# Deviations scale the W0 products of layer 0, weights queued first, two value accumulators, later jobs

**Profiler page.** One profiled execution on the slowest core, in us unless ns is written; L12 is line 12 of the kernel. 1 busy time (PEld: TensorE's weight loads), 2 busy tenths in 40 slices (PEclk: granted clock), 3 DMA queues, 4 the chain that ended last, 5 costly groups with the idle time before them and its releaser, 6 DMA issues.

```text
span 670.1 us, 9468 instructions; the slowest of 8 cores (662.9 to 670.1 us)
## 1 busy us (share of the span) xinstructions
PE 605.1 (90%) x3530; PEld 201.0 (30%) x3530; DVE 577.6 (86%) x866; ACT 419.5 (63%) x884; POOL 28.2 (4%) x22
## 2 busy tenths in 40 slices
PE   0569989998989989899997999999999999899994
PEld 0452223223222422243322333322233323222322
DVE  6149993997759579989988999999988899999986
ACT  2179997695368266764575985795765665356623
POOL 0300000000000000000000000000000007400001
PEclk9988997998889799889999999999999999899997
DMA  8948999999959903300000300000000000000000
GB/s 240 349 159 267 308 346 344 312 346 343 321 199 322 356 23 127 125 1 2 1 0 1 125 2 1 0 1 1 1 1 1 0 2 1 0 1 2 1 1 12
DMA packets 11621, 77.84 MB, mean 116 GB/s; under 512 B 2121, under 2 KB 2153, under 8 KB 2866
## 3 DMA queue, kind: packets, MB, share of 16 engines
q1 hardware_dynamic: 11124, 76.35, 34.1%
q10 hardware_dynamic: 446, 0.83, 0.4%
HBM read 76.88 MB, written 0.29 MB: 115 GB/s over the span
## 4 chain that ended last, share of the span: by engine, by line
PE 65%; DVE 21%; ACT 5%; issue 5%; DMA 3%; ACTq 0%; DVEq 0%
PE ps L1397 30%; PE ps L1404 15%; DVE T L815 9%; PE ps L1239 8%; DVE T L953 4%; PE ps L1247 4%; ACT pos L396 2%; DMA pw<-in_Pw 2%; DVE T0s L953 2%; PE ps L1436 2%; PE ps L1279 1%; DMA xs<-in_x 1%; PE ps L1280 1%; PE ps L1300 1%; ACT R L581 1%
## 5 line engine op out<-in xcount | busy, mean ns | idle before, releaser
L953 DVE SCALAR_TENSOR_TENSOR T<-R,th,M 128x512 f32<-128x512 f32 x336 | 234.1, 766 | 3.4 <-PE ps L1404 3.4
L815 DVE SCALAR_TENSOR_TENSOR T<-r,th,pos 128x1024 f32<-128x1024 f32 x128 | 159.1, 1278 | 27.3 <-PE ps L1247 23.2
L1397 PE MATMUL ps<-T,Ws 128*64 128x512 f32 x672 | 152.8, 600 | 0.1
L1239 PE MATMUL ps<-T,wh 128*64 128x512 f32 x512 | 130.8, 648 | 15.0 <-DVE T L815 7.9
L605 ACT ACTIVATE Ws<-h,bt 128x64 f32<-128x64 f32 x512 | 129.3, 335 | 20.8 <-PE ps L1404 10.6
L396 ACT ACTIVATE pos<-raw 128x2048 bf16<-128x2048 int32 x64 | 118.5, 1898 | 17.1 <-DVE T L815 17.1
L953 DVE SCALAR_TENSOR_TENSOR T0s<-R,th,M 128x512 f32<-128x512 f32 x176 | 119.7, 745 | 2.5 <-PE ps L1404 2.0
L1404 PE MATMUL ps<-T,bt 128*32 128x512 f32 x672 | 82.1, 609 | 5.3 <-DVE T L953 5.3
L1397 PE MATMUL ps<-T0s,Ws 128*64 128x512 f32 x352 | 82.4, 608 | 4.4 <-ACT A0s L501 3.2
L595 ACT ACTIVATE M<-Mt,onesF 128x512 bf16<-128x512 bf16 x64 | 46.2, 722 | 50.7 <-DVE T L953 34.8
L1397 PEld LDWEIGHTS ps<-T,Ws 128*64 128x64 f32 x672 | 46.1, 138 | 101.4 <-issue 98.1
(11 more groups left out here) (222 smaller groups left out, 336.6 us busy)
## 6 DMA issues: line engine op xcount, KB each, us to landing
raw<-in_adj SPq DMA_DIRECT2D x64, 1024.0 KB, 14.2
R<-row_scores SPq DMA_DIRECT2D x3, 2048.0 KB, 8.0
r<-layer_row_scores SPq DMA_DIRECT2D x3, 512.0 KB, 20.1
xs<-in_x SPq DMA_DIRECT2D x1, 1024.0 KB, 6.2
qkv<-in_qkv ACTq DMA_DIRECT2D x1, 390.0 KB
av<-in_a ACTq DMA_DIRECT2D x1, 256.0 KB
row_scores<-sT SPq DMA_DIRECT2D x1, 144.0 KB
pw<-in_Pw ACTq DMA_DIRECT2D x1, 128.0 KB
```

The source lines that it names most:

```text
L815: nc.vector.scalar_tensor_tensor(out=T0[:, num % TS, :], in0=r0[:, p % 2, :], scalar=th0[:, jt:jt + 1], in1=pos[:, (p * NG1 + jt // UJ) % ...
L953: p = nc.vector.scalar_tensor_tensor(out=T[u][:, h, :], in0=R[g % 2][:, h, :], scalar=th[:, jt, S * H + h:S * H + h + 1], in1=M[:, u, :], ...
L1239: last = nc.tensor.matmul(ps[F * e:F * e + F, half, :], W0e[:, jq * TG + e, :], moving(e, half), start=first, stop=last_jq)
L1397: last = nc.tensor.matmul(ps[p0:p0 + F, 3 * Q + hh // 2, :], Ws[:, u, h, :], T[u][:, h, :], start=(jt == j0), stop=(jt == j1 - 1))
```

**Timings so far.**

| what | value |
|---|---|
| median of 3 runs | 670.79 us (668.79 to 724.09) |
| profiled execution, its time | 672.02 us |
| its span, slowest core | 670.1 us (cores: 662.9 to 670.1) |
| TensorE busy | 605.1 us (90%) |
| VectorE busy | 577.6 us (86%) |
| ScalarE busy | 419.5 us (63%) |
| HBM read | 76.88 MB |
| first tile of layer 0 starts | 46.83 us |
| first tile of layer 1 starts | 279.9 us |

**Task.**

```python
h = max(layernorm(x), 0)
Wh = h @ W
e = leaky((Wh @ a_src)[:, None] + (Wh @ a_dst)[None, :], 0.2)      # layer 0, one head
p = softmax(where(adj > 0, e, -9e15), axis=1)
x = x + elu(p @ Wh)
h = max(layernorm(x), 0)
# layer 1, 8 heads: Q, K, V = h @ w + b; scores by the class clip(adj, 0, 7); adj < 0 counts as 0
x = x + (softmax(leaky(S1 + S2, 0.2), axis=1) @ Vh) @ Pw + Pb
```

**Change tried.**

- TensorE transposes the centred rows as soon as they are centred; ScalarE takes max(x, 0) while it copies them out; the reciprocal deviation multiplies the products with W0 instead, by VectorE for five blocks and by ScalarE for three. The four VectorE steps that scaled the rows are gone.
- The weights of layer 1 are queued by SyncE ahead of `adj` and no longer by ScalarE; the products of these weights are made after the row maximum instead of before the layer norm's transposes.
- All eight classification steps (`code`) are VectorE's; GpSimd did three of them.
- Odd passes accumulate the values in banks 3 and 4, even passes in 0 and 1; the row sums stay in bank 2, which is copied out first.
- In a pass, copying out, finishing, elu, the transposes and the scores of the pass before stand later; some ScalarE jobs stand between the two casts of a unit pair.
- The mean of h comes from a product on TensorE. The last four steps for the first table of layer 1 stand behind the last tile of layer 0.

```diff
+            sp.dma_start(qkv[:, :, :], QKV).then_inc(ld_w1, 16)
+            sp.dma_start(av[:, :, :, :], a1).then_inc(ld_w1, 16)
+            sp.dma_start(pw[:, :, :], Pw).then_inc(ld_w1, 16)
+            sp.dma_start(pb[:, :], Pb.partition_broadcast(P)).then_inc(ld_pb, 16)
...
                     if u - RS < 2 * NG1 and u % 2 == 0:
-                        coded, count = CODED[(u - RS) // 2]
-                        sp.wait_ge(coded, count)
+                        sp.wait_ge(code_v, (u - RS) // 2 + 1)
...
-            pool.wait_ge(ln_done, LN0)
-            for g in range(POOL_CODES):
-                pool.wait_ge(raw_ld[2 * g % RS], 16 * (2 * g // RS + 1))
-                classes(nc.gpsimd, g).then_inc(code_p, 1)
...
-            act.wait_ge(ld_x, 16)
-            act.dma_start(qkv[:, :, :], QKV).then_inc(ld_w1, 16)
-            act.dma_start(av[:, :, :, :], a1).then_inc(ld_w1, 16)
-            act.dma_start(pw[:, :, :], Pw).then_inc(ld_w1, 16)
-            act.dma_start(pb[:, :], Pb.partition_broadcast(P)).then_inc(ld_pb, 16)
...
+            def h0_transposed(g):
+                act.wait_ge(hT_ps, g + 1)
+                nc.scalar.activation(h0T[:, g * 4:(g + 1) * 4, :], ps[:, g, :].rearrange("p (q i) -> p q i", i=P), ACT.Relu)\
+                    .then_inc(hT_sb, 1)
...
             ln_square(0, 0, NT // 2)
             act.wait_ge(w0T_ps, 1)
             nc.scalar.activation(w0T[:, :], ps[0:F, 4, 0:F], ACT.Copy).then_inc(w0T_sb, 1)
+            h0_transposed(0)
+            h0_transposed(1)
             ln_square(1, NT // 2, NT)
...
+            h0_transposed(2)
+            h0_transposed(3)
...
-            for g in range(LN0):
-                act.wait_ge(hT_ps, g + 1)
-                nc.scalar.activation(h0T[:, g * 4:(g + 1) * 4, :], ps[:, g, :].rearrange("p (q i) -> p q i", i=P), ACT.Copy)\
-                    .then_inc(hT_sb, 1)
-                if g in (1, 3):
-                    cast(g // 2)
+            act.wait_ge(rr_made, 1)
+            for c in range(ACT_WH, NI):
+                act.wait_ge(wh_ps, c + 1)
+                for b in range(IB):
+                    t = c * IB + b
+                    nc.scalar.activation(wh[:, t, :], ps[:, c, b * (F + 2):(b + 1) * (F + 2)], ACT.Copy,
+                                         scale=stat[:, 2, t:t + 1]).then_inc(wh_sa, 1)
+            cast(0)
+            cast(1)
...
             cast(2)
+            cast(3)
             act.wait_ge(srow_ps, 1)
...
-            cast(3)
-            values0(2 * G8, NT)
+            act.wait_ge(s_ps, 1)
...
             cast(4)
             cast(5)
+            act.wait_ge(dexp, 2)
+            values0(2 * G8, NT)
...
                 if q > 0:
                     act.wait_ge(a0_tr, q)
-                for m in range(3):
-                    nc.scalar.activation(A0s[:, m, :], ps[:, m, :], ACT.Copy).then_inc(a0_sb, 1)
+                for m, bank in ((2, 2), (0, 3 * (q % 2)), (1, 3 * (q % 2) + 1)):
+                    nc.scalar.activation(A0s[:, m, :], ps[:, bank, :], ACT.Copy).then_inc(a0_sb, 1)
...
-            SQUARES_AT = {(0, 5): 0, (0, 7): 1, (1, 2): 2, (1, 4): 3}
+            SQUARES_AT = {(0, 3): 0, (0, 5): 1, (0, 7): 2, (1, 0): 3}
 
             for u in range(2 * PN, NU1):
                 p, g, half = (u // 2 - PN) // NG1, (u // 2 - PN) % NG1, u % 2
                 if half == 0:
-                    if p == 0 and g == 2:
+                    if p == 0 and g == 1:
+                        h_positive()
+                    if p == 0 and g == 4:
+                        doubled()
+                    if p == 0 and g == 6:
                         h_means()
-                        doubled()
+                    if p > 0 and g == 1:
+                        sums_out(p - 1)
+                    if p > 1 and g == 2:
+                        pair_hT(p - 2)
+                    if p > 1 and g == 4:
+                        t_out(2 * (p - 2))
+                    if p > 1 and g == 5:
+                        t_out(2 * (p - 2) + 1)
+                    if p < NP - 1 and g == 6:
+                        rows_r(p + 1)
+                else:
                     if (p, g) in SQUARES_AT:
                         squares(SQUARES_AT[p, g])
-                    if p > 0 and g == 0:
-                        sums_out(p - 1)
-                    if p > 0 and g == 3:
+                    if p > 0 and g == 4:
                         pair_elu(p - 1)
                     if p > 0 and g == 5:
                         pair_square(p - 1)
-                    if p > 1 and g == 1:
-                        pair_hT(p - 2)
-                    if p < NP - 1 and g == 6:
-                        rows_r(p + 1)
-                if p > 1 and g == 2:
-                    t_out(2 * (p - 2) + half)
-                    if p == 2 and half == 1:
+                    if p == 2 and g == 7:
                         own_out()
                 cast(u)
 
+            t_out(2 * (NP - 3) + 1)
             pair_square(NP - 2)
...
-                    link.mark(nc.vector.scalar_tensor_tensor(out=rr, in0=t, scalar=1.5, in1=rr, op0=ALU.add,
-                                                             op1=ALU.mult))
+                    step = nc.vector.scalar_tensor_tensor(out=rr, in0=t, scalar=1.5, in1=rr, op0=ALU.add, op1=ALU.mult)
+                    if n == LN_LAST - 1 and run < 2:
+                        step.then_inc(rr_made, 1)
+                    else:
+                        link.mark(step)
...
             ln_step(2, HT, NT, 1)
             for n in range(3, LN_LAST):
                 ln_step(n, 0, NT, 1)
-            for q in range(LN0):
-                ln_step(LN_LAST, q * NT // LN0, (q + 1) * NT // LN0, 1)
-
-            for g in range(NI):
-                dve.wait_ge(wh_ps, g + 1)
-                nc.vector.tensor_copy(wh[:, g * IB:(g + 1) * IB, :],
-                                      ps[:, 4 + g % 4, 0:IB * (F + 2)].rearrange("p (t f) -> p t f", f=F + 2))\
+            dve.wait_ge(rr_made, 1)
+            for c in range(ACT_WH):
+                dve.wait_ge(wh_ps, c + 1)
+                nc.vector.tensor_tensor(wh[:, c * IB:(c + 1) * IB, :],
+                                        ps[:, c, 0:IB * (F + 2)].rearrange("p (t f) -> p t f", f=F + 2),
+                                        stat[:, 2, c * IB:(c + 1) * IB].unsqueeze(2).to_broadcast([P, IB, F + 2]), ALU.mult)\
                     .then_inc(wh_sb, 1)
 
-            dve.wait_ge(wh_sb, NI)
+            dve.wait_ge(wh_sb, ACT_WH)
+            dve.wait_ge(wh_sa, (NI - ACT_WH) * IB)
...
             VALUES0_AT = {1: (TG, G8), 4: (G8, 2 * G8)}
-            CODE_AT = {4 * (g - 1) + 1: g for g in range(POOL_CODES, NG1)}
-            FINISH_AT = {9: (0, 1), 10: (2, 3), 11: (4,), 12: (5,)}
-            LN_AT = {19: (0,), 20: (1,), 24: (2,), 25: (3, 4), 26: (5, 6), 27: (7, 8), 28: (9, 10), 29: (11, 12),
+            FINISH_AT = {14: (0, 1), 15: (2, 3), 16: (4,), 17: (5,)}
+            ELU_AT = {17: 0, 20: 1}
+            LN_AT = {21: (0,), 22: (1,), 24: (2,), 25: (3, 4), 26: (5, 6), 27: (7, 8), 28: (9, 10), 29: (11, 12),
                      30: (13, 14), 31: (15,)}
...
-                    if p == 0 and jt in CODE_AT:
-                        g = CODE_AT[jt]
-                        dve.wait_ge(raw_ld[2 * g % RS], 16 * (2 * g // RS + 1))
-                        classes(nc.vector, g).then_inc(code_v, 1)
-                    if p == 0 and jt == 30:
...
-                        if jt in (13, 18):
-                            elu_step(p - 1, 0 if jt == 13 else 1)
+                        if jt in ELU_AT:
+                            elu_step(p - 1, ELU_AT[jt])
                         for n in LN_AT.get(jt, ()):
                             pair_ln(p - 1, n)
 
-                    if p == NP - 1 and jt == 14:
+                    if p == NP - 1 and jt == 23:
...
-                    if p == NP - 1 and jt == 21:
...
+            dve.wait_ge(bmE_ps, 1)
+            link(nc.vector.tensor_copy(bmxE[:, :], ps[:, 5, P:P + H]))
+            nc.vector.tensor_tensor(bt[:, 0:JE, 0:H], bt[:, 0:JE, 0:H],
+                                    bmxE[:, :].unsqueeze(1).to_broadcast([P, JE, H]), ALU.subtract).then_inc(tab_in, 1)
+            link(nc.vector.tensor_tensor(bmcE[:, :], bmxE[:, :], cb[:, 0:H], ALU.add))
+            nc.vector.tensor_scalar(bmnE[:, :], bmcE[:, :], -(1.0 - SLOPE), None, ALU.mult).then_inc(tab_in, 1)
...
             def h_transposed(g):
-                pe.wait_ge(ln_done, g + 1)
+                pe.wait_ge(ln_cen, g // 2 + 1)
...
             def w_h(c):
-                pe.wait_ge(hT_sb, c // 2 + 1)
+                pe.wait_ge(hT_sb, min(c + 1, LN0))
                 if c >= 4:
-                    pe.wait_ge(wh_sb, c - 3)
-                elif c == 0:
-                    pe.wait_ge(s_sb, 4)
+                    pe.wait_ge(wT_sb, 4)
                 for q in range(2):
-                    last = nc.tensor.matmul(ps[:, 4 + c % 4, 2 * q * (F + 2):2 * (q + 1) * (F + 2)],
```

(187 more changed lines are left out.)

118 lines of the change are left out of this document (27 added, 91 removed).

**Outcome.** Slower: a run takes 2.0% more time than it did.

The change made the kernel slower: 682.98 us median of 4 runs (679.68 to 684.46) against 669.79 us, a ratio of 1.0197 with a 95% interval of 1.0141 to 1.0252. The forecast was 635 us, between 621 and 653. Medians are of all runs; the ratios leave out the few slow ones, in which the cores of one die had a lower clock.

The account below looks back on a forecast made before the run. The prediction took TensorE and VectorE, both fully busy in a full pass, to bound layer 0's passes near 50 us each. It summed 670.8 - 16 (start) - 20 (passes, net) to about 635 us, range 621 to 653.

Parts of the forecast that it names:

- The start: Before the first pass: weights queued first, earlier transposes and weight products off the chain bring the first tile 16 us earlier.
- The passes: Layer 0's four passes, 233 us: 26 us less waiting, about 6 us given back, net 20 us less.
- the waits at the switches: Pass switches of layer 0: copying out holds TensorE, clock 0.50; removing most of this and the mid-pass wait gives 26 us.
- the wait in the middle of a pass: Mid-pass in layer 0, both engines thin out; removing most of this and the switch loss was put at 26 us.
- The price of 6 us: Layer 0: three more classifications on VectorE, ScalarE jobs closer to users and table steps behind last tile cost about 6 us.
- The rival named in the forecast: Adjacency loads over layer 0 run at some 260 GB/s, ending near 275 us: about 668 us; within 2% had 0.08.
- The floor: A full pass keeps TensorE and VectorE busy 5.00 of 5 us at full clock; none gets much below 50 us.

**Why the prediction was wrong.**

The main cause of the slower time is the place of the copying out in ScalarE's order. The change moved the three copies of a finished pass behind two more casts of `adj`, and at the first switch from one pass to the next behind a square of the class codes too. The row sums have one bank, so TensorE cannot go on before the first copy is done; on the slowest core it waited 22.3 us at the three switches instead of 7.0 (over the cores 21.0 to 23.8 instead of 7.0 to 9.1), VectorE stood still because its buffers were not freed, and the clock fell to its lower level. With that one line put back the kernel took 656.8 us instead of 683.0, and the same line moved in the kernel before took that from 669.7 to 687.4 us.

- **The start.** The forecast took 16 us off the way to the first tile: weights queued first, transposes ahead of the deviations. TensorE's wait for the weights, 10.9 us, is gone. Measured 14.7 us on the slowest core and 15.0 us in the mean of eight (44.3 to 29.3 us). Right, mechanism and size.
- **The passes, the step that failed.** The forecast had 26 us come back because "two value accumulators and later jobs remove most of both" the waits at the switches and the wait in the middle of a pass. It counted the second set for the values and left out that the row sums still have one bank, and it took "later" for harmless without reading what stands ahead of the copies in ScalarE's order. On the slowest core the four passes together got 26.7 us longer (17.4, 8.4, 1.8 and -0.9), where 20 us less was forecast. The 26 us were too many even without this: with the copies put back, passes 1 to 3 together took 170.5 us instead of 177.1, 6.6 us less.
- **What was right in it.** The wait in the middle of a pass does go. VectorE's wait there for ScalarE's elu was 7.7 us before (core 1, `DVE xs L856 <- ACT sq L509: 7.7, 1, 7.7`) and is 2.1 us after (`DVE xs L867 <- ACT sq L511: 2.1, 1, 2.1`). With the copies put back, pass 2 takes 55.3 us against 61.8 us before. In the kernel as changed the switch ate this: 61.7 us.
- **The price of 6 us for the work added to the passes** was too low. With the copies put back, pass 0 still takes 63.2 us against 53.1 us before: 10 us. ScalarE's time accounts for all of them. From the first tile to the copies it is busy for 57.8 us instead of 52.4 (core 1), of which a third square ahead of the copies is 3.9 us, and it waits for adjacency for 4.4 to 5.7 us over the cores, where it waited for none; the two are the whole pass on every core. The new sums for the mean of h cut from 16 products to one and three classifications given back to GpSimd bring the pass to 60.1 us, and to 57.6 us on the three cores where ScalarE waits for no adjacency; with the copies left late, the same two edits singly gave 0.4 and 2.2 us. No run took the square and the cast, 5.7 us, from ahead of the first copies. So even with the copies put back the time is 656.8 us and not 635: the start's gain is there, and the passes as a whole give nothing (233.7 us against 230.2 before).
- **The rival named in the forecast,** adjacency at 260 GB/s that ends near 275 us, did not happen: the changed kernel moved 329 GB/s from 60 to 100 us and 330 from 100 to 140 us. Its last load did land as late as before (237.7 us against 236.4, core 1), but it followed the passes: with the copies put back it landed at 222.1 us. ScalarE waited for adjacency 5.6 us in all on the slowest core, in pass 0. The forecast named a limit of supply as the danger, and in the main it was an order of instructions.
- **The floor.** The forecast put it at 50 us a pass, and no pass got below that in any run; the shortest of any core was 53.0 us, pass 0 of the kernel before.

The clock's part: behind the 12.8 us wait the granted clock was 0.50 of 2.4 GHz, and the next 16 products of the row sums took 3.52 us; the next group of 16, 7 us later and at the full clock, took 1.92 us. The Trainium skill, "TensorE: Matmul & The Clock Gate", section "What's actually happening", has the idle array at 1.2 GHz by default; the rows agree (0.50 from 95 to 105 us).

**What to carry to other kernels.**

A second accumulator does not free a switch by itself: a bank of the next pass's first products that is not doubled still sets a wait, so look at who copies it and what stands ahead of that copy in the copying engine's order. Copied early, the single bank here cost no wait at the second and third switch; two casts later it cost 4.7 to 4.8 us at each. A job that releases another engine should not be moved "later" together with jobs that release nobody: read the order of the queue instruction by instruction at the switch, not the engine's mean load (ScalarE was busy 63% of the span before, and its order cost 26 us). When work ahead of a loop gets shorter, ask which engine fills the first pass: here ScalarE's work and its wait for adjacency did, and 3.5 of the 15 us won at the start were lost in the passes even with the copies put back.

**What the runs showed of the hardware that was not expected.**

The clock fell while TensorE counts as fully busy, behind stretches of narrow products. Some 10 us into each pass after the first stand 16 products that transpose and sum the copied banks, 64 columns or 1 column each under a full weight load; the kernel after, core 1, windows of 5 us:

```profile
110.00:115.00 5.00, 5.00 (x34) 1.37 (x31) 4.53 (x5) 2.55 (x3) 0.00 (x0) 1.00 1.01 336
115.00:120.00 5.00, 5.00 (x34) 4.36 (x35) 2.23 (x2) 3.26 (x2) 0.00 (x0) 0.73 0.98 294
120.00:125.00 5.00, 5.00 (x24) 0.89 (x20) 0.52 (x1) 0.00 (x0) 0.00 (x0) 0.59 1.02 286
```

TensorE is busy 5.00 of 5 us in all three, and the clock goes to 0.59; the values behind it take 3.68 us instead of 1.94 us:

```profile
112.69 1.94 PE L1241 MATMUL ps<-T,wh 128*64 128x512 f32 x8
...
119.00 3.68 PE L1241 MATMUL ps<-T,wh 128*64 128x512 f32 x8
```

It fell behind this stretch on all eight cores, but not behind every such stretch: in the next pass of the same run core 3 has the same 16 products from 172.8 to 176.5 us and a granted clock of 1.00 from 170 to 185 us. The new sums for the mean of h, products of two columns over 5.1 us, did the same in pass 0: 0.50 from 60 to 65 us on core 1, and 1.00 in the same window of the run that had one such product instead of 16. On seven of the eight cores the clock fell there; on core 2 it stayed at 1.00. What decides between the two is open. A loss at a switch is therefore not gone with its wait: with the copies put back, the lowest window of 5 us between 105 and 115 us had a granted clock of 0.54 to 0.82 on the eight cores.
